# Moving ScalarE's and VectorE's work around the first attention slots, and adding products of constants on TensorE

### What does this kernel compute?

```python
def _L0_attn_ref(x, wq, wk, wv, wo):
    q = bitlinear(x, wq).reshape(B, S, N_KV, G, HEAD_DIM)
    k = bitlinear(x, wk).reshape(B, S, N_KV, HEAD_DIM)
    v = bitlinear(x, wv).reshape(B, S, N_KV, HEAD_DIM)
    scores = jnp.einsum('bskgd,btkd->bkgst', q, k) * sm_scale
    scores = jnp.where(causal, scores, -inf)
    probs = jax.nn.softmax(scores, axis=-1)
    out = jnp.einsum('bkgst,btkd->bskgd', probs, v)
    return bitlinear(out.reshape(B, S, D_MODEL), wo)

def _L0_ffn_ref(x, W1, W2, W3):
    hidden = silu(einsum('bsd,hd->bsh', x, W1)) * einsum('bsd,hd->bsh', x, W3)
    return jnp.einsum('bsh,dh->bsd', fwht(hidden), W2)

x = x + _layernorm(_L0_attn_ref(_layernorm(x), ...))
x = x + _layernorm(_L0_ffn_ref(_layernorm(x), W1, W2, W3))
...
```

### What does the change do?

Five things are done. VectorE's small operations on vectors of constants move from before slot 0 to after slot 2. The copy that rounds the Hadamard matrix (`hadr`) goes from VectorE to ScalarE, before slot 0. ScalarE's two writes of ones rows for batch 1 go from the ends of slots 1 and 2 to before slot 0. TensorE's Hadamard product goes from after the fifth row piece of slot 1 to the start of slot 1. And TensorE gets 16 products of constants (128x128 by 128x512, bf16, `identb` by `identb`), whose result nobody reads, into bank 7: two before each of slot 0's six row pieces and four at the start of slot 2. The arithmetic of the outputs is the same.

```diff
-        def slots(body):
+        def slots(body, third=None):
             for n in range(SLOTS):
                 body(n, n % 2, n // 2)
+                if n == 2 and third:
+                    third()
...
-            dve.wait_ge(s_vec, 16)
-            chain.step(dve.tensor_tensor(so2[:, :], wsc[:, 3:4], wsc[:, 3:4], ALU.mult))
...
-            dve.wait_ge(s_w2, 32)
-            dve.tensor_copy(hadr[:, :], had[:, :]).then_inc(w2_split, 1)
-            chain.step(dve.tensor_tensor(ubw[:, :], ubk[:, :], vec[:, WD, :], ALU.subtract))
+            def vector_constants():
+
+                dve.wait_ge(s_vec, 16)
+                chain.step(dve.tensor_tensor(so2[:, :], wsc[:, 3:4], wsc[:, 3:4], ALU.mult))
+                for q, v in enumerate(MIXES):
+                    chain.step(dve.tensor_scalar(omt[:, q, :], vec[:, v, :], -1.0, 1.0,
+                                                 ALU.mult, ALU.add))
+                chain.step(dve.tensor_tensor(ubk[:, :], vec[:, UK, :], vec[:, BK, :], ALU.add))
+                chain.step(dve.tensor_scalar(nwd[:, :], vec[:, WD, :], -1.0, None, ALU.mult))
+                chain.settle()
+                chain.step(dve.tensor_tensor(ubw[:, :], ubk[:, :], vec[:, WD, :], ALU.subtract))
...
-            slots(slot)
+            slots(slot, vector_constants)
...
             for b in range(B):
                 if b >= 1:
                     first_high(b)
+                    act.wait_ge(s_w2, 32)
+                    act.copy(hadr[:, :], had[:, :]).then_inc(w2_split, 1)
...
             act.wait_ge(butterfly, 1)
             act.copy(w2hi[:, :, :], w2b[:, :, :]).then_inc(butterfly, 1)
+            ones_rows(1, 0)
+            ones_rows(1, 1)
...
-                if n in (1, 2):
-                    ones_rows(1, n - 1)
...
+            def keep_busy(count, bank):
+
+                for _ in range(count):
+                    pe.matmul(ps[:, bank, :].rearrange("p (n c) -> p n c", c=P), identb[:, :],
+                              identb[:, :].unsqueeze(1).to_broadcast((P, TPB, P)),
+                              start=True, stop=True)
...
+                if n == 1:
+
+                    pe.wait_ge(butterfly, 3)
+                    pe.wait_ge(w2_split, 1)
+                    for c in range(4):
+                        for j, half in enumerate((w2hi, w2lo)):
+                            mm = pe.matmul(
+                                ps[:, 4 + c, :], hadr[:, :],
+                                half[:, 2 * c:2 * c + 2, :].rearrange("p c d -> p (c d)"),
+                                start=(j == 0), stop=(j == 1))
+                        mm.then_inc(w2_mm, 1)
                 if has(n, 4) and n % 2:
                     out_rows(n - 4)
                 for what, u in ORDER:
+                    if n == 0 and what in ("rows", "next"):
+                        keep_busy(2, 7)
+                    if n == 2 and (what, u) == ("cols", 0):
+                        keep_busy(4, 7)
...
-                    if n == 1 and (what, u) == ("rows", 4):
-
-                        pe.wait_ge(butterfly, 3)
-                        pe.wait_ge(w2_split, 1)
-                        for c in range(4):
-                            for j, half in enumerate((w2hi, w2lo)):
-                                mm = pe.matmul(
-                                    ps[:, 4 + c, :], hadr[:, :],
-                                    half[:, 2 * c:2 * c + 2, :].rearrange("p c d -> p (c d)"),
-                                    start=(j == 0), stop=(j == 1))
-                            mm.then_inc(w2_mm, 1)
```

### Where does the old version spend its time?

The page is one execution under the profiler, slowest core; times in us unless marked ns, Lnnn a source line. Parts: engine busy times, 40 slices in busy tenths (PEclk is TensorE's granted clock), DMA queues, the critical chain, the costliest instruction groups (busy, mean ns, idle before and its releaser), DMA issues.

```text
span 563.9 us, 9855 instructions
## 1 busy us (share of the span) xinstructions
PE 436.9 (77%) x3348; PEld 303.8 (54%) x3348; DVE 356.6 (63%) x858; ACT 271.6 (48%) x518; POOL 226.7 (40%) x301
## 2 busy tenths in 40 slices
PE   1856799999997759788888152497879799999844
PEld 1634455555553348676777141376658566666433
DVE  5595458878873254946548989688673355555336
ACT  7314757767778424141683154352352355655402
POOL 5870224434566430601310254226627135565600
PEclk9956669999999779989799666678989999999958
DMA  7482071111330029600000000299902245444282
GB/s 215 140 147 96 23 99 45 36 36 45 118 102 7 1 80 331 200 1 1 1 1 1 28 28 28 82 230 244 301 29 99 80 111 148 135 140 117 64 309 77
DMA packets 52032, 56.02 MB, mean 99 GB/s; under 512 B 10244, under 2 KB 42893, under 8 KB 51984
## 3 DMA queue, kind: packets, MB, share of 16 engines
q1 hardware_dynamic: 47536, 46.67, 31.1%
q0 software_dynamic: 4448, 8.73, 4.6%
HBM read 35.61 MB, written 21.73 MB: 102 GB/s over the span
## 4 chain that ended last, share of the span: by engine, by line
PE 51%; DVE 22%; ACT 8%; issue 7%; POOL 4%; DMA 4%; SPq 2%; DVEq 0%; ACTq 0%; POOLq 0%
PE ps L2234 7%; PE ps L1971 5%; PE ps L1950 4%; PE ps L2021 4%; PE ps L1929 4%; PE ps L2257 4%; PE ps L2009 3%; PE ps L2215 3%; PE ps L2010 3%; PE ps L2011 3%; PE ps L1983 2%; DVE st L935 2%; ACT probs L1619 2%; DVE h_lo L1102 1%; PE ps L2349 1%
## 5 line engine op out<-in xcount | busy, mean ns | idle before, releaser
L1619 ACT ACTIVATE probs<-ps 128x512 f32<-128x512 f32 x160 | 87.0, 598 | 42.1 <-PE ps L1950 41.4
L1035 DVE TENSOR_REDUCE negm<-ps 128x2 f32<-128x1024 f32 (+1 forms) x64 | 67.6, 1082 | 16.6 <-PE ps L1939 16.1
L843 POOL DMA_INDIRECT y_slots_scratch<-yblk,ids x48 | 47.0, 979 | 50.0 <-issue 29.5
L677 POOL TENSOR_TENSOR rstd<-ve,halfneg 128x4 f32<-128x4 f32 x15 | 16.2, 1079 | 112.5 <-DVE ve L964 46.9
L1929 PE MATMUL ps<-k_all,q_ring 64*128 64x512 f32 (+3 forms) x256 | 51.9, 412 | 7.0 <-DVE negm L1035 4.2
L1971 PE MATMUL ps<-probs,v_all 128*32 128x128 f32 (+3 forms) x512 | 50.9, 474 | 4.8 <-DVE att L1063 3.2
L1950 PE MATMUL ps<-q_ring,k_all 64*128 64x512 f32 (+3 forms) x256 | 42.8, 392 | 14.8 <-ACT probs L1619 13.2
L1659 ACT CAST h_hi<-hf 128x512 fp32r<-128x512 f32 x28 | 17.4, 620 | 65.7 <-DVE hf L1093 63.5
L1950 PEld LDWEIGHTS ps<-q_ring,k_all 64*128 64x128 f32 x256 | 22.4, 201 | 48.7 <-ACT probs L1619 37.6
L1434 DVE COPY xcol<-ps 128x256 f32<-128x256 f32 x48 | 20.4, 424 | 39.2 <-PE ps L2215 39.2
L1038 DVE TENSOR_REDUCE negm<-ps 128x4 f32<-128x1024 f32 (+1 forms) x32 | 30.6, 959 | 21.2 <-PE ps L1939 21.2
(11 more groups left out here) (327 smaller groups left out, 1339.2 us busy)
## 6 DMA issues: line engine op xcount, KB each, us to landing
x_sorted_scratch<-pad SPq DMA_DIRECT2D x6, 1072.0 KB, 12.3
xblk<-x_sorted_scratch SPq DMA_DIRECT2D x96, 67.0 KB
wgu<-in_moe_w SPq DMA_DIRECT2D x4, 1536.0 KB, 17.5
q_ring<-q_parts_scratch SPq DMA_DIRECT2D x64, 64.0 KB
ycomb<-y_slots_scratch SPq DMA_DIRECT2D x8, 512.0 KB, 6.6
wd<-in_moe_w SPq DMA_DIRECT2D x1, 3072.0 KB, 18.4
sraw<-in_moe_w SPq DMA_DIRECT2D x6, 384.0 KB, 3.1
q_parts_scratch<-qparts SPq DMA_DIRECT2D x4, 512.0 KB, 4.5
```

Source lines behind the costliest of these rows:

```text
L843: pool.indirect_dma_start(out=y_slots, out_offset=bass.IndirectOffsetOnAxis(ap=ids[:, i:i + 1], axis=0), in_=yblk[:, i % YR, :], in_offset ...
L1035: dve.tensor_reduce(negm[:, par, :, hp, qt], pair_of, AX.X, ALU.max, negate=True).then_inc(s1_read, 1)
L1619: act.activation(probs[:, par, u, :], ps[:, col_unit(g, u), :], ACT.Exp)\
```

### How fast was the old version?

| | |
|---|---|
| time, median of three | 564.64 us (560.38 to 565.92) |
| profiled execution's own time | 565.75 us |
| its span | 563.9 us |
| TensorE matmul busy | 436.9 us, 77% of the span |
| VectorE busy | 356.6 us, 63% |
| ScalarE busy | 271.6 us, 48% |
| GpSimd busy | 226.7 us, 40% |
| mean granted TensorE clock | 0.871 of full speed |

### Did it help?

The edit saved 1.3% of the run time.

The changed kernel takes 558.23 us (median of 4, 553.65 to 560.96) against 565.28 us for the kernel before: ratio 0.9872, 95% interval 0.9826 to 0.9918. Measured again beside two other kernels it took 559.60 us (median of 6) against 565.02: ratio 0.9903, interval 0.9865 to 0.9942. So it is faster by about 1%, 5 to 7 us.

What follows compares the result with a forecast made beforehand. The prediction took the first slots as bound by a chain through ScalarE and TensorE's low clock. 7.2 + 2 + 3, less 1 for added work and about 1.5 for the maxima's trip, is near 9.5 us: 564.6 to 555, range 549 to 562.

Steps and rivals of the forecast that it cites:

- the likeliest case: The whole kernel faster by over 1%, chance 0.74; within 1% had 0.21 and slower by over 1% had 0.05.
- largest term: ScalarE's chain through the first slots: both writes of ones rows, 3.60 us each, leave the path, 7.2 us.
- the start of slot 0: VectorE begins slot 0's maxima some 2 us earlier without its 2.26 us copy and small operations; gain capped by `w2lo`.
- the product could come up to 5 us sooner: TensorE's Hadamard product started at 45.85 us; `w2lo`, ending at 40.56, holds it, so up to 5 us sooner.
- 1 us for them on the path: 16 constant products add 5 us of TensorE time, mostly while it waits for VectorE or `w2lo`; about 1 us on the path.
- the trip of the maxima through DRAM: It replaces the writes of ones on the path; one leg is 2.47 us, and about 1.5 us are lost to it.
- The clock term: TensorE, no longer idle, may hold clock 1.00 through slots 2 to 4, saving up to 3 us of about 10 at 0.50.

### Why was the prediction right, and what it missed?

The forecast was 555 us in a range of 549 to 562, faster by over 1% as the likeliest case; 558.23 us was measured, and 559.60 when it was repeated. The direction and range held. The gain was put at 9.5 us and came out at 7.1 and 5.4.

**The main cause is the work that left the chain through the first slots, and the two writes of ones rows, 3.60 us each, are by themselves enough for most of the gain.** The turn of slot 4's row maxima on VectorE came at 78.31 us in the kernel before and at 63.81 and 68.73 us in two traces of the changed kernel, the first of its fastest execution and the second of one near the median. Moving the writes alone brought it to 69.02 us and the kernel before to a ratio of 0.9915 (0.9882 to 0.9948), 4.8 us of the 5.4 to 7.1. That step stood in the forecast as its largest term, 7.2 us. That the writes are also the larger part inside the whole change isn't shown: with everything else changed and the writes put back the kernel took 560.87 us, ratio 0.9917 (0.9885 to 0.9949), 4.7 us under the kernel before. Each half wins nearly the same, and both together win little more.

**The earlier start of slot 0 and of the Hadamard product counts too, but doesn't add up.** The forecast gave 2 us to the start of slot 0, and said that the product could come up to 5 us sooner. In the first trace VectorE's first maxima came at 31.24 us in place of 34.13, and the product at 41.12 in place of 45.78, right after GpSimd's `w2lo`, as argued. In the second they came at 33.17 and 44.58 us: there `w2lo` was done at 40.17, and slot 0's row pieces and constant products at clock 0.50 held the product. With VectorE's work put back the ratio was 0.9942 (0.9910 to 0.9974), with the product put back 0.9958 (0.9929 to 0.9986), so the changed kernel loses more by either than by the writes put back. Each of these parts put back leaves a kernel between the two, and the losses sum to more than the gain. That they overlap because all of them pass through the same key load is argued, not shown.

**The products of constants are not what made it faster, and their cost was put too low.** Without them the kernel took 559.51 us, ratio 0.9887 (0.9841 to 0.9933), not to be told from the changed kernel. Added alone to the kernel before they made it 3 us slower (ratio 1.0056, 1.0029 to 1.0084). The forecast took 1 us for them on the path and said that they run mostly while TensorE waits; on the chain that ended last they take 5.9 us in the first trace and 6.6 in the second. At clock 0.50 two of them take 1.03 us, and VectorE then waits 1.2 us for TensorE at a time. What they seem to give in return is the clock: from 38 to 40 us it is 0.93 or more in six of the ten traces that have them in slot 0, and 0.50 in all four traces without them. In those six slot 1's turn of the maxima is at 41.1 to 41.7 us, in the other four at 43.1 to 45.3 us, against 41.5 to 42.3 us without them. (Two of the other four also have VectorE's work ahead of slot 0.) So they cost up to 3 us where the clock has not come up; that the two effects about cancel in the median is argued.

**The step that was mis-sized is what replaces the ones.** The forecast named the trip of the maxima through DRAM, 1.5 us. The runs show another wait and a larger one. The early slots got 14.5 us shorter up to slot 4 (63.81 against 78.31 us), more than was forecast; then the load of batch 1's keys, 1 MB in one piece, stood ahead of the query load that the next slot needs. TensorE waited 3.86 us, fell to clock 0.50 behind it, and the lead was 9.9 us at slot 6. In a second trace the wait was 4.6 us and the lead fell from 9.6 to 4.2 us. So the range held partly because a larger gain and a larger loss made up for each other. In the seven traces in which the queries were issued 3.0 to 4.0 us behind the keys in one piece, TensorE waited 2.8 to 4.7 us; in the three in which they were issued 7.1 to 8.1 us behind them, the kernel before among these, it didn't wait. With the load given out as one of its four transfers a slot, on top of ten more products, the wait was gone, slot 4 took 7.8 us in place of 12.1, and the kernel took 555.36 us; all its six executions (to 556.76) were faster than the fastest of the changed kernel beside it (557.58). It is 3.4 us under the same kernel with the load in one piece, with intervals that overlap (0.9798 to 0.9872 and 0.9811 to 0.9917), and on the changed kernel alone the spread load took 557.03 us (0.9806 to 0.9910), so what the load alone costs the whole isn't clear of the noise. Spread in the same way in the kernel before, the load gave nothing (ratio 0.9990, 0.9962 to 1.0017): there the queries came long enough behind it. The wait was thus one that only the faster slots could show. The Trainium skill's page "DMA: Bandwidth & Descriptors" (Queues, rings and completion order) says that on each DMA engine descriptors are consumed in ring order; the trace agrees, with queries issued at 64.28 us, behind keys issued at 61.23, and TensorE let go at 73.65. Whether that order makes the wait, or only the DMA engines being full (share 1.04 to 1.07 from 64 to 72 us), wasn't told apart.

**The clock term was of the right order and not reliable.** The forecast put 3 us on a clock that holds through slots 2 to 4. In the first trace it was 1.00 from 40 to 72 us; in an execution of the same code up to slot 3 that lost it from 46 to 60 us, the way from slot 2's turn to slot 4's took 19.7 us in place of 15.0, 4.7 us more. In the second trace it was 0.50 up to 42 us and 0.60 on average from 50 to 54, and slot 4 came 4.9 us later than in the first, but 1.9 of these were lost ahead of slot 0, with the clock at 0.50 from 24 to 30 us, 1.2 in slot 0, and 1.8 from slot 1's turn to slot 4's. The first trace was the fastest of its four executions, the second near the median of its six. The Trainium skill's page "TensorE: Matmul & The Clock Gate" (HAM oscillation — how this bites in real kernels) describes clocks lost again at each wait on a DMA; the trace agrees, 1.00 before the wait for the queries and 0.50 at 74 us behind it. What decides in one execution that the clock holds through the thin stretch at 44 to 48 us isn't settled: ten more products there gave 558.77 us against 559.60, within the interval. That the spread between executions is all the clock's wasn't shown either.

### What carries over to other kernels?

Look for work without a deadline (constant rows, small vectors) in an in-order engine's queue between two steps of the critical chain, and move it to where that engine idles: here two copies of 3.60 us were worth 4.8 us alone. When a stretch gets faster, look at the bulk transfers that were issued inside it, for one that slow slots hid may now stand ahead of a small urgent load; issue it in parts, with as few issues as possible. Here that took away a wait of about 4 us, and what it saved of the whole was at most 3.4 us by the medians and not clear of the noise. Take a trace near the median before sizing a gain: here the first trace had slot 4 14.5 us ahead and the second 9.6. Filling TensorE with products of constants is worth a separate run with and without them: at clock 0.50 a pair took 1.03 us, at 1.00 0.60 us, and the longer ones make their own wait.

### What did the runs show of the hardware that wasn't expected?

- The same instructions, in two executions, ran from 46 us at clock 1.00 or at 0.50 for over 10 us, and slot 4's turn of the maxima differed by 4.6 us (63.81 and 68.36). In a third the clock was 0.50 from 24 to 30 us already, where the first had 1.00, and slot 0's maxima began 1.9 us later.
- VectorE's copy of 128x128 (f32 to fp32r) took 2.26 us in the kernel before, and 0.23 us at 33.89 us in the kernel that had only the products added. In the first case a GpSimd operation of 2.34 us (128x1024, f32) ran from 31.71 to 34.05 us, beside the copy's 31.88 to 34.14; in the second the same operation had ended at 33.62. But there three smaller operations of VectorE (128x2) took 2.47 us from 31.24 us, beside it, and the first maxima began at 34.10 us, as before (34.13). So the short copy gained nothing by itself. That GpSimd's operation holds up whichever comes next on VectorE is a reading of these rows, not a test.
- The sync engine's issues have a price of their own: 16 issues for the keys in place of 4 came with waits for the maxima of 1.48 and 2.71 us in slots 7 and 8 in the one trace taken, of an execution 5.5 us above its median, with the DMA engines mostly idle.
